# Attention probabilities turned by VectorE blocks and transfers through device memory

## The diff under test

In the five attention stages TensorE no longer turns the probabilities. VectorE turns the scaled quad in 32x32 blocks from `Pr` into `PT`; the sync engine stores a whole unit (128x1024) in device memory and loads it back in four transfers that put the blocks where they belong in `PA`. `PA` holds two units and is read with a stride by `weigh`. In TensorE's order the second half's scores come before the first half's weighting, the next group's first scores before pieces 8 and 9, and the second half's weighting behind them. Which engine drains which piece, the order on VectorE, ScalarE and GpSimd, and the moments of the weight loads follow. The masked stage keeps its transposes on TensorE.

```diff
@@ sync
-            def load_weights(ph):
-                for to, src in rows_of(ph):
+            def load_weights(ph, rows=slice(None)):
+                for to, src in list(rows_of(ph))[rows]:
                     sp.dma_start(to, src).then_inc(raw_loaded, 16)
+            def move_unit(ph, g, u):
+                n = units_before(ph, g) + u
+                sp.wait_ge(blocks_turned, 2 * n + 2)
+                sp.dma_start(units[u, :, :], PT[:, :, :].rearrange("p a b -> p (a b)")).then_inc(unit_out, 16)
+                sp.wait_ge(unit_out, 16 * n + 16)
+                rows = units[u, :, :].rearrange("(i a) (j r) -> j a i r", i=4, j=4)
+                for j in range(4):
+                    sp.dma_start(PA[32 * j:32 * (j + 1), u % 2, :].rearrange("a (i r) -> a i r", i=4),
+                                 rows[j, :, :, :]).then_inc(unit_back, 16)
...
+                if attends(ph):
+                    if turned(nxt[0]):
+                        load_context(*nxt)
+                    move_unit(ph, g, 2)
+                    move_unit(ph, g, 3)
+                    if opens(g):
+                        sp.wait_ge(wa_split, wa_due(ph, A_CHUNKS[ph]))
+                        load_weights(ph + 1, slice(0, first_rows(ph + 1)))
+                    if proj:
+                        move_unit(*proj, 0)
...
+                        move_unit(*proj, 1)
@@ scalar
             def exps(ph, g, i, scores):
...
+                if attends(ph) and (not isinstance(turns, int) or turns > 0):
+                    act.wait_ge(blocks_turned, turns)
@@ vector
-            def drain_turned(ph, g, i):
-                dve.wait_ge(t_full, quads_before(ph, g) + i + 1)
-                dve.tensor_copy(PA[:, i % 4, :], psS[i % 4][:, :]).then_inc(pt_ready, 1)
+            def turn_blocks(ph, g, i):
+                n = units_before(ph, g) + i // 2
+                dve.wait_ge(p_ready, quads_before(ph, g) + i + 1)
+                if not isinstance(n, int) or n > 0:
+                    dve.wait_ge(unit_out, 16 * n)
+                if i % 2 and (not isinstance(n, int) or n > 1):
+                    dve.wait_ge(pv_done, quads_before(ph, g) + i - 3)
+                dve.transpose(PT_blocks[:, i % 2, :, :, :],
+                              Pr[:, i % 4, :].rearrange("p (h j b) -> p h j b", h=4, j=4)).then_inc(blocks_turned, 1)
@@ tensor
                 def weigh(j):
-                    pe.wait_ge(pt_ready, qb + 2 * j + 2)
+                    pe.wait_ge(unit_back, 64 * (units_before(ph, g) + j) + 64)
...
+                                moving = PA_heads[:, j % 2, :, e, 2 * b + p, :]
                                 ins = pe.matmul(psO[j % 2][e * HD:(e + 1) * HD, at:at + P],
-                                                V[:, b, h * HD:(h + 1) * HD], PA[:, 2 * (j % 2) + e, at:at + P],
+                                                V[:, b, h * HD:(h + 1) * HD], moving,
...
-                for i in range(2 if late else 4):
-                    turn_probabilities(ph, g, i)
...
-                for k in range(4):
+                piece(0)
+                piece(1)
+                scores(ph, g, 1)
+                for k in range(2, 6 if late else 2):
                     piece(k)
-                    if late and k < 2:
-                        turn_probabilities(ph, g, 2 + k)
                 weigh(0)
                 weigh(1)
-                scores(ph, g, 1)
-                for k in range(4, 8):
+                for k in range(6 if late else 2, 8):
                     piece(k)
-                turn_probabilities(ph, g, 4)
-                turn_probabilities(ph, g, 5)
+                scores(*proj, 0)
                 piece(8)
-                turn_probabilities(ph, g, 6)
-                turn_probabilities(ph, g, 7)
                 piece(9)
                 weigh(2)
                 weigh(3)
-                scores(*proj, 0)
                 piece(10)
                 piece(11)
                 tail()
```

More of the change, by code:

```diff
@@ L217, in quads_before, with units_before @@
     return GROUPS * before(QUADS, ph) + g * QUADS[ph]
+def units_before(ph, g):
+    return 2 * UNITS // 2 * (GROUPS * sum(attends(p) for p in range(ph)) + g)
 def quads_behind(ph, g):
@@ L287, in build @@
         K = big[:, 2 * CH:4 * CH].rearrange("p (f n) -> p f n", f=PAIRS)
-        PA = big[:, 4 * CH:6 * CH].rearrange("p (i n) -> p i n", i=4)
+        PA = big[:, 4 * CH:6 * CH].rearrange("p (v n) -> p v n", v=2)
+        PA_heads = big[:, 4 * CH:6 * CH].rearrange("p (v i s h b) -> p v i s h b", v=2, i=4, s=2, h=4, b=32)
+        PT_blocks = PT[:, :, :].rearrange("p a b -> p (a b)").rearrange("p (j s h b) -> p s h j b", j=4, s=2, h=4, b=32)
         V = big[:, 6 * CH:8 * CH].rearrange("p (b n) -> p b n", b=2)
@@ L360, in build @@
         pt_ready = sem("pt_ready")
+        blocks_turned = sem("blocks_turned")
+        unit_out, unit_back = sem("unit_out"), sem("unit_back")
         pv_done = sem("pv_done")
@@ L461, in build @@
         kept_lo = nc.dram_tensor("kept_lo", (GROUPS, P, 2, GT), F32, kind="Internal").ap()
+        units = nc.dram_tensor("turned_units", (UNITS, P, CH), F32, kind="Internal").ap()
         block = ctx.enter_context(nc.Block())
@@ L511, in fetch_context, with first_rows @@
                 sp.dma_start(cTl[:, :, :].bitcast(F32), kept_lo[bass.ds(g, 1), :, :, :].rearrange("g p c n -> p (g c) n")).then_inc(context_back, 16)
+            def first_rows(ph):
+                return {SELF: 2, CROSS: 4, FF: 1}[KIND[ph]]
             def body(ph, g, left):
-                nxt = prepared(ph, g, left)
+                nxt, proj = prepared(ph, g, left), projected(ph, g, left)
                 if KIND[ph] == L1:
@@ L519, in body @@
                         fetch_context(0)
[L520 to L527, removed]
+                if attends(ph):
[8 more added lines that the diff above has]
+                        move_unit(*proj, 0)
+                        if reloaded(nxt[0]):
+                            sp.wait_ge(g_full, uses_before(ph, g) + 12)
+                            fetch_context(nxt[1])
+                        move_unit(*proj, 1)
+                    if turned(nxt[0]):
+                        for k in (0, 1):
+                            sp.wait_ge(g_drained[k], halves_before(ph, g) + body_uses(ph, left) // 2)
+                        keep_context(nxt[1])
+                    if opens(g):
+                        sp.wait_ge(wb_split, wb_due(ph, B_CHUNKS[ph]))
+                        load_weights(ph + 1, slice(first_rows(ph + 1), None))
                 if ph == LAST:
@@ L547, in _ @@
                     fetch_context(1)
+                if attends(ph) and opening_uses(ph):
+                    for u in range(2):
+                        move_unit(ph, 0, u)
                 if attends(ph):
                     body(ph, 0, LOOP)
[L550 to L554, removed]
+                if ph < LAST and KIND[ph] == FF:
+                    sp.wait_ge(wa_split, wa_due(ph, A_CHUNKS[ph]))
+                    sp.wait_ge(wb_split, wb_due(ph, B_CHUNKS[ph]))
                     load_weights(ph + 1)
@@ L602, in body @@
             def body(ph, g, left):
-                if attends(ph):
-                    for i in range(4):
-                        normalise(ph, g, i)
                 if KIND[ph] != L1:
@@ L618, in body @@
                     low_part(ph + 1, 0)
+                if projected(ph, g, left):
+                    for i in range(4):
+                        normalise(*projected(ph, g, left), i)
+                if left == 1 and attends(ph):
                     pool.wait_ge(wa_split, wa_due(ph + 1, 2))
@@ L631, in _ @@
             for ph in range(len(KIND)):
+                if attends(ph) and opening_uses(ph):
+                    for i in range(4):
+                        normalise(ph, 0, i)
                 groups(pool, body, ph)
@@ L758, in attention @@
                 p0 = 12 if proj else 8
[L759 to L780, removed]
@@ L781, in attention, with third_piece @@
-                if not proj:
+                late = opens(g) and opening_uses(ph)
+                def third_piece():
+                    drain_q(proj[0], 2, ub + 4)
+                    drain_k(2, ub + 5)
+                if proj:
+                    drain_q(proj[0], 0, ub)
+                    if opens(g):
+                        round_b(ph, 0)
+                    if left == 0:
+                        round_chunk(ph + 1, 4)
+                    drain_k(0, ub + 1)
+                    if opens(g):
+                        round_b(ph, 1)
+                    if left == 0:
+                        round_chunk(ph + 1, 5)
+                else:
@@ L782, in attention @@
                     drain_hidden(0, ub)
+                for i in range(4, 8):
+                    exps(ph, g, i, psS[i % 4])
+                if late:
+                    third_piece()
                 round_o(ph, g, 0)
                 round_o(ph, g, 1)
[L785 to L788, removed]
```

(141 more changed lines are left out.)

4 lines of the change are left out of this document (2 added, 2 removed).

## The program it belongs to

```python
def attention(x, ctx, Wq, Wk, Wv, Wo, bo):
    q = (x @ Wq).reshape(b, n, HEADS, D_HEAD)
    k = (ctx @ Wk).reshape(b, m, HEADS, D_HEAD)
    v = (ctx @ Wv).reshape(b, m, HEADS, D_HEAD)
    sim = jnp.einsum('bihd,bjhd->bhij', q, k) * SCALE
    attn = jax.nn.softmax(sim, axis=-1)
    out = jnp.einsum('bhij,bjhd->bihd', attn, v).reshape(b, n, HEADS * D_HEAD)
    return out @ Wo + bo
```

## Where the time went without the edit

| | |
|---|---|
| Median time | 1979.68 us |
| Profiled execution, its time | 1979.87 us |
| Profiled execution, its span | 1977.7 us |
| TensorE busy, matmuls (weight loads) | 99% (92%) |
| VectorE, ScalarE, GpSimd busy | 69%, 56%, 28% |
| Granted TensorE clock, mean | 1.00 of full |
| Data moved by DMA | 60.45 MB, mean 31 GB/s |

### Profiler output for the unedited kernel

One profiled execution on the slowest core, in us unless ns is written; L12 is line 12 of the kernel. 1 busy time (PEld: TensorE's weight loads), 2 busy tenths in 40 slices (PEclk: granted clock), 3 DMA queues, 4 the chain that ended last, 5 costly groups with the idle time before them and its releaser, 6 DMA issues.

```text
span 1977.7 us, 48883 instructions
## 1 busy us (share of the span) xinstructions
PE 1949.2 (99%) x17536; PEld 1814.2 (92%) x17536; DVE 1368.6 (69%) x3708; ACT 1103.6 (56%) x4030; POOL 563.6 (28%) x552
## 2 busy tenths in 40 slices
PE   7999999999999999999999999999999999999999
PEld 6999999999999988888889999999999999999999
DVE  7776677777786643555678777776666777778765
ACT  5555566565663434545456656655555656566543
POOL 1232233232443310101113323332232322234433
PEclk9999999999999999999999999999999999999999
DMA  4200000201005020000002000011000020000000
GB/s 153 92 0 0 0 18 17 97 16 32 12 8 169 0 86 27 11 5 11 17 1 108 22 11 21 2 40 47 0 0 0 23 76 22 11 21 2 12 16 17
DMA packets 35892, 60.45 MB, mean 31 GB/s; under 512 B 6592, under 2 KB 24000, under 8 KB 34240
## 3 DMA queue, kind: packets, MB, share of 16 engines
q1 hardware_dynamic: 35344, 57.68, 9.1%
q10 hardware_dynamic: 432, 1.21, 0.2%
HBM read 52.59 MB, written 6.29 MB: 30 GB/s over the span
## 4 chain that ended last, share of the span: by engine, by line
PE 93%; DVE 4%; ACT 1%; DMA 1%; issue 1%; POOL 0%; SPq 0%; ACTq 0%; DVEq 0%; POOLq 0%
PE psG L1519 12%; PE psG L1521 11%; PE psG L1520 11%; PE psS L1617 8%; PE psS L1565 8%; PE psO L1654 7%; PE psO L1519 5%; PE psO L1521 5%; PE psO L1520 5%; PE psS L1521 2%; PE psS L1520 2%; PE psS L1519 2%; PE psO L1811 1%; PE psG L1531 1%; PE psS L1786 1%; PE psS L1790 1%
## 5 line engine op out<-in xcount | busy, mean ns | idle before, releaser
L590 POOL TENSOR_TENSOR Pr<-Pr,rsum 128x512 f32<-128x512 f32 x352 | 372.1, 1062 | 1214.7 <-DVE rsum L1113 1212.4
L693 ACT ACTIVATE Pr<-psS,negmax 128x128 f32<-128x128 f32 x1408 | 496.5, 394 | 114.6 <-DVE negmax L1093 114.6
L1519 PE MATMUL psG<-hTh,WAh 128*128 128x256 f32 x1120 | 329.1, 294 | 1.4 <-issue 1.0
L693 ACT ACTIVATION_READ_ACCUMULATOR Pr<-psS,negmax 128x1 f32 x1408 | 329.8, 234 | 0.0
L1521 PE MATMUL psG<-hTh,WAl 128*128 128x256 f32 x1120 | 316.5, 283 | 0.0
L1520 PE MATMUL psG<-hTl,WAh 128*128 128x256 f32 x1120 | 316.4, 283 | 0.0
L1093 DVE TENSOR_REDUCE negmax<-psS 128x4 f32<-128x512 f32 x352 | 222.7, 680 | 98.6 <-PE psS L1617 97.8
L1519 PE MATMUL psO<-WBh,Oh 128*128 128x256 f32 x864 | 252.0, 292 | 0.0
L1521 PE MATMUL psO<-WBh,Ol 128*128 128x256 f32 x864 | 244.3, 283 | 0.0
L1520 PE MATMUL psO<-WBl,Oh 128*128 128x256 f32 x864 | 244.2, 283 | 0.0
L1519 PEld LDWEIGHTS psG<-hTh,WAh 128*128 128x128 f32 x1120 | 213.9, 191 | 8.7 <-issue 1.6
(11 more groups left out here) (184 smaller groups left out, 4369.5 us busy)
## 6 DMA issues: line engine op xcount, KB each, us to landing
cTh<-kept_hi SPq DMA_DIRECT2D x16, 256.0 KB, 2.7
cTl<-kept_lo SPq DMA_DIRECT2D x16, 256.0 KB, 3.0
cRaw<-in_ctx SPq DMA_DIRECT2D x16, 192.0 KB, 2.5
raw<-in_L_xattn_Wq SPq DMA_DIRECT2D x3, 1024.0 KB, 4.9
raw<-in_L_xattn_Wo SPq DMA_DIRECT2D x3, 1024.0 KB, 13.0
raw<-in_L_xattn_a_Wo SPq DMA_DIRECT2D x2, 1024.0 KB, 14.4
kept_hi<-cTh SPq DMA_DIRECT2D x8, 256.0 KB, 2.1
kept_lo<-cTl SPq DMA_DIRECT2D x8, 256.0 KB, 2.3
```

The lines of the kernel that those rows point to most:

```text
L590: pool.tensor_tensor(p4, p4, rsum[:, i % 4, :].unsqueeze(2).to_broadcast([P, 4, P]), ALU.mult).then_inc(p_ready, 1)
L693: ins = act.activation(Pr[:, i % 4, h * P:(h + 1) * P], scores[:, h * P:(h + 1) * P], ACT.Exp, bias=negmax[:, i % 4, h:h + 1], accum_out=e ...
L1519: pe.matmul(ps, lh, rh, start=start, stop=False)
```

## Expected

TensorE was taken to bound the kernel, with 93% of the chain of waits its own work. 1980 us less 138 for the removed transposes, plus 10 of waits, gave 1852 us, range 1832 to 1895.

## Measured

Change in run time: +3.8%.

The kernel after takes 2055.49 us, the median of 4 runs (2050.14 to 2060.25); the kernel before took 1980.5 us beside it (4 runs). The ratio is 1.0377, with a 95% interval of 1.0344 to 1.0411: slower by 3.8%. The profiled execution took 2059.59 us, its span is 2057.8 us, and its mean granted TensorE clock 0.973.

A forecast was written before the change was run, and what follows sets the result against it.

The forecast's parts named there:

- What it saves: TensorE in the attention stages: 1280 of 1408 transposes removed, 0.104 us each, 133 us; by chain share 144 us.
- The step that failed: Last unit of a group: maxima, exponentials, scaling, turning and round trip need about 14 us, within about 15 us.
- The steps before the trip: Last unit's maxima, four exponentials, scaling and turning, counted with the round trip in about 14 us.
- The queue: Units' way through device memory: 6 to 7 us per round trip, with no separate term for units queueing behind each other.
- The trip: A unit's 512 KB out to device memory and 512 KB back, estimated at 6 to 7 us.
- The 15 us that stand ready: Between second half's scores and its weighting: eight pieces of 1.45 us and the next scores, about 15 us.
- The allowance for openings and weight loads: Waits at the openings and where 4 MB of weights share the queue: 10 us in all.
- The counter-case that was named: Round trips over 11 us, or VectorE held and TensorE's banks late; 5 us a group gives 2045 us; slower 0.05.

## Afterwards

### Why the prediction was wrong

The prediction was 1852 us, within 1832 to 1895; the kernel takes 2055.49 us, and went the other way.

**The main cause** is the way the probabilities take through device memory: with the stores and loads left out, and the order of all engines in place, the kernel took 1919.03 us, 136 us less. Of these, 84 us go when two things are changed together, with the same bytes moved by the same transfers: a second buffer for the turned unit, and the third and fourth unit's stores issued before either is waited for (1971.49 us, 0.9942 of the kernel before). The second buffer alone gave 15 us (2040.29 us). In the changed kernel the third unit's store (2.6 us) stops two engines: VectorE, which has one buffer and cannot turn the fourth unit, and the sync engine, which then has four loads to issue (1.74 us) before it comes to the fourth unit's store. From the third unit's store to the fourth unit's weighting 12.2 us pass, with both things mended 10.8.

**What it saves was sized about right.** The prediction took 0.104 us for each of the 1280 transposes, 133 us. In the kernel without transfers TensorE is busy for 1838.8 us against 1949.2, 110 us less, although some of it ran at the lower clock. VectorE's transpose was taken to cost what the copy costs (0.684 us) and took 0.701 us.

**The step that failed** is the time that the last unit of a group needs: about 14 us from the second half's scores, for maxima, exponentials, scaling, turning and a round trip of 6 to 7 us, where about 15 us stand ready. In a loop group of cross-attention it took 18.6 us in the changed kernel (from 1191.22 to 1209.82 us of the trace). Three terms of it were too small:

- The steps before the trip. 14 less 6 to 7 leaves them 7 to 8 us. Without any transfer they took 9.6 us.
- The queue. Each unit was counted as if it had the way to itself. The fourth unit was turned 1.4 us later (11.0 us behind the scores), since VectorE had stood behind the third unit's store; with a second buffer it was turned in time, and then stood for 1.3 us because the sync engine was at the third unit's loads.
- The trip. It took 7.6 us: 3.36 us for the fourth unit's store beside the third's loads, then 4.25 us from the issue of its own loads until the weighting ran.

The 15 us that stand ready were not the fault. With its waits taken off, TensorE came to the fourth unit's weighting 15.8 us behind the scores in that group, and 17.0 us in a self-attention group. The prediction had looked at self-attention alone. A cross-attention group leaves a part of the context products out and is shorter (33.0 us against 34.9 before), and three of the five stages that the change touches are of that kind. The last weighting waits 1.87 us in the cross-attention group and 0.98 us in a self-attention group, and the loop groups of cross-attention gained nothing: 33.0 to 35.0 us instead of 29.7 (33.0 less the 3.3 us of transposes). Those of self-attention gained, all but one, 1.2 to 1.6 us of 3.3.

**The allowance for openings and weight loads** was 10 us. The two openings alone cost 28 us more than before (11.4 and 16.6). (The second is the stretch from the masked stage to the end of the next stage's first group.) The bursts of weight loads cost about 15 to 20 us: with only 64 columns of each weight row loaded the kernel took 2039.33 us. In the openings a share has nothing to do with transfers: without them the two stretches were still 5.2 and 10.5 us longer than before. And without transfers TensorE still waited 37.4 us for drains of projection banks; in the cross-attention group above one such drain stands right behind a transpose in VectorE's order (begun at 1195.58 and 1196.18 us), and TensorE waits 0.95 us for it. The new order has that price of its own; with all transfers gone the kernel gained 62 us, not the 128 us that were forecast.

**The clock** was not in the sum at all. Before, the mean granted clock was 1.00; after, it is 0.973. In this trace the granted clock is either full or half, 2.4 or 1.2 GHz, so TensorE stood at the lower level for (1 - 0.973) x 2057.8 x 2 = 111 us. One fall, in windows of the trace (behind the window's bounds and length stand the busy times of TensorE, of its weight loads, of VectorE, ScalarE and GpSimd; then the granted clock, the DMA share and GB/s):

```profile
1375.00:1382.00 7.00, 4.48 (x44) 3.50 (x42) 5.53 (x12) 5.27 (x26) 2.45 (x3) 1.00 0.58 174
1382.00:1386.00 4.00, 4.00 (x16) 3.06 (x11) 0.98 (x2) 1.99 (x9) 0.63 (x1) 0.57 1.03 308
1386.00:1393.00 7.00, 6.94 (x56) 6.56 (x54) 3.88 (x10) 2.10 (x5) 1.04 (x1) 1.00 0.54 180
```

TensorE had idled 2.52 us for a load (1378.6 to 1381.1), and then the clock is down for 3.4 us. All 26 falls in this trace stand at idle stretches of TensorE: 16 begin within 1.2 us behind the end of one of 1.9 to 3.6 us, ten inside one of 2.1 to 8.1 us. Twelve other idle stretches of over 1.9 us had no fall; so such a stretch makes a fall likely, not certain. What one costs can be read from two loop groups of the same stage that are otherwise alike, with 3.0 and 3.1 us of idle time: 33.20 us without a fall and 34.81 us with one of 3.4 us, so about 1.6 us; 111 us at the lower level are 33 times that, some 50 us. The kernel without transfers agrees: it has the same matmuls and 84 us less at the lower level, and TensorE is busy for 43 us less. The page "TensorE: Matmul & The Clock Gate" of the Trainium skill says in "What's actually happening" that the clock is throttled by default and activity releases it, and that there are two levels and none between. The trace agrees: it has two levels, and each fall stands at idle time.

**The sum, from the two profiles.** The span grew by 80 us. The transposes took away 133; TensorE's idle time grew by 147 (175.6 less 28.5); the clock took about 50; the rest, some 16 us, is not assigned. Without transfers: idle time grew by 49 us and 27 us stood at the lower level, and the span fell by 61.

**The counter-case that was named** came true in its direction: round trips of over 11 us, or VectorE held by an unready unit so that TensorE's banks come free late, would make the kernel slower, and 5 us a group would end at 2045 us. It had a chance of 0.05. That the time is so near to 2045 is luck. No single trip took over 11 us; the 12.2 us are two trips that overlap only in part. The late banks were for the most part not due to the transfers (39.9 us of such waits with them, 37.4 without). And the loop groups lost 3.3 to 5.3 us each against the forecast in cross-attention but about 2 in self-attention; the openings and the weight bursts, some 45 us, are a large part of the rest.

**On fixed costs.** A store of 512 KB lands in 2.6 us where one of 256 KB took 2.1 before, and a load of 128 KB in 2.8 us where one of 256 KB took 2.7, so most of it does not depend on size. The Trainium skill, "DMA: Bandwidth & Descriptors", section "Rules for kernel authors", advises to issue a DMA early and to wait on its semaphore late, since the fixed setup cost then overlaps. The run with both stores issued before the first wait is this rule at work: 69 us less than with the second buffer alone, with not a byte less moved.

### What to carry to other kernels

A trip through device memory is a queue with an engine at its head: before taking its latency into a sum, write down who issues it, what that engine waits for between two issues, and how far apart two consecutive trips can start. Time the steps before the trip as they stand in the engines' order, not as a sum of durations. Issue what is independent before waiting for anything; a second buffer is worth little until the issuing engine uses it (15 us alone, 84 us together with the order of issue). And read the slack in every kind of group that the change touches, not in one; where TensorE is the bound, two microseconds of idle time in a group can cost more than two: here a fall of the clock behind them cost another 1.6.

### What the runs showed of the hardware

Each of the 26 falls of TensorE's clock in the changed kernel stood at an idle stretch of at least 1.9 us, and 12 of the 38 stretches that long had no fall. With 28.5 us of idle time in the whole span the mean clock was 1.00, with 77.7 us (no transfers) 0.993, with 116.1 us (two buffers, both stores issued first) 0.99, with 175.6 us (the changed kernel) 0.973. Moving 168 MB more through device memory and SBUF (228.26 MB against 60.45) did not slow VectorE's transposes (701 ns against 702 without transfers). Issuing four loads of 128 KB holds the sync engine for 1.73 us, 0.43 us each, two thirds of the 2.6 us that a store of 512 KB needs to land. A store that went out right behind four loads took 3.4 us in a group of the changed kernel and in one with two buffers, one that went out alone 2.6 us.
